# A residual linear layer with adapters: half of the outputs of 28 row blocks computed by Strassen's scheme, the stack product in bf16

## The diff under test

Row blocks 4 to 31 are taken in 14 pairs for outs 1024-2047. For a pair, x and V are 2 x 2 blocks (two row blocks by two halves of the contraction; those halves by two 512-wide halves of the outs), and seven products of 24 matmuls (`seven`) take the place of four tiles of 48. Four of V's operands are sums of blocks, built once while `p4` runs its eight tiles (`t_build` on VectorE, `t_three` on GpSimd, high parts by `t_his` on ScalarE). Four of x's operands are sums S1 to S4, built for every pair by VectorE (`prep_s1` to `prep_s4`) with ScalarE making the high parts. VectorE adds the products up from PSUM into SBUF (five additions), ScalarE rescales rows, GpSimd scales columns and stores. `p3` does outs 0-1023 only, `p4` batch 0 only, and all 32 blocks are kept in DRAM.

The stack holds three bf16 parts instead of two fp32 parts: 99 rows instead of 66.

```diff
...
-    STACK = 4 * RANK + 2
+    STACK = 6 * RANK + 3
...
-    g_dram = nc.dram_tensor("g_stack", (BATCHES, 4 * RANK, OUTS), F32).ap()
-    gb_dram = nc.dram_tensor("bias_stack", (2, OUTS), F32).ap()
...
+    g_dram = nc.dram_tensor("g_stack", (BATCHES, 6 * RANK, OUTS), BF16).ap()
+    gb_dram = nc.dram_tensor("bias_stack", (3, OUTS), BF16).ap()
...
-        p3 = Phase(FB + NB, BATCHES - FB - NB, (0, 1, 2, 3), p2.after(), 0)
-        p4 = Phase(0, FB + NB, (2, 3), p3.after(), 0)
+        p3 = Phase(FB + NB, BATCHES - FB - NB, (0, 1), p2.after(), 0)
+        p4 = Phase(0, 1, (2, 3), p3.after(), 0)
...
+        KEPT_EACH = 1 + (BLOCKS - FIRST) // 2
+        G_ROWS = (0, 1, 2, 0, 1, 0)
+        G_STORES = len(G_ROWS)
...
-            for dup in range(2):
-                for part, src in enumerate(parts):
-                    r0 = (2 * part + dup) * RANK
-                    eng.dma_start(g_dram[:, r0:r0 + RANK, cols], src.bitcast(F32)).then_inc(g_out, 16)
...
+            for row, part in enumerate(G_ROWS):
+                r0 = row * RANK
+                eng.dma_start(g_dram[:, r0:r0 + RANK, cols], parts[part]).then_inc(g_out, 16)
...
+                sp.wait_ge(kept[slot], 32 * KEPT_EACH)
+            for j in range(PER_BATCH):
+                sp.wait_ge(tile_done, p4.n0 + (j - 1) * p4.c + 1)
+                sp.dma_start(xt[:, j % 2].rearrange("p s k c -> p (s k c)"), xt_dram[j]).then_inc(back_in[j % 2], 16)
+                sp.dma_start(t_t[:, j % 2, :], tt_dram[j]).then_inc(back_in[j % 2], 16)
...
+            sp.wait_ge(tile_done, p4.n0 + 1)
+            for i, pair in enumerate(STR):
+                a, b = 2 * pair, 2 * pair + 1
+                if i >= 2:
+                    sp.wait_ge(prod, done(i - 2, P3_DONE))
+                sp.dma_start(a21_s4[i % 2], part(b, 0)).then_inc(a21_in[i % 2], 16)
+                sp.dma_start(t_t[:, t_slot(i, 0), :], tt_dram[a]).then_inc(ts_in[i % 2], 16)
+                sp.dma_start(t_t[:, t_slot(i, 1), :], tt_dram[b]).then_inc(ts_in[i % 2], 16)
+                if i:
+                    sp.wait_ge(prod, done(i - 1, P4_DONE))
+                    sp.wait_ge(prep_step, prepd(i - 1, S2_AT + 2))
+                sp.dma_start(a22, part(b, KB // 2)).then_inc(a22_in, 16)
+                if i:
+                    sp.wait_ge(prod, done(i - 1, P1_DONE))
+                    sp.wait_ge(prep_step, prepd(i - 1, S1_AT + 2))
+                sp.dma_start(a11, part(a, 0)).then_inc(a11_in, 16)
+                if i:
+                    sp.wait_ge(prod, done(i - 1, P2_DONE))
+                    sp.wait_ge(prep_step, prepd(i - 1, S3_AT + 2))
+                sp.dma_start(a12, part(a, KB // 2)).then_inc(a12_in, 16)
...
+                f3 = xf[:, 3]
+                if k == 0:
+                    pool.wait_ge(tile_done, p4.n0 + 1)
+                pool.tensor_tensor(f3, b_part(0, 1, 1, k), b_part(0, 0, 1, k), ALU.subtract).then_inc(tb_pool, 1)
+                pool.wait_ge(tb_pool, TB_POOL * k + 1)
+                pool.tensor_tensor(f3, f3, b_part(1, 1, 1, k), ALU.add).then_inc(tb_pool, 1)
+                pool.wait_ge(tb_pool, TB_POOL * k + 2)
+                pool.tensor_tensor(f3, f3, b_part(1, 0, 1, k), ALU.subtract).then_inc(tb_pool, 1)
+                pool.wait_ge(tb_hi, 4 * k + 4)
+                pool.tensor_tensor(t_parts_v[:, 2, 1, k], f3, t_parts_v[:, 2, 0, k], ALU.subtract).then_inc(tb_pool, 1)
...
+            def store_pair(i, kind, row, col, sbuf, waited, count):
+                cols = slice(HALF + col * TILE, HALF + (col + 1) * TILE)
+                own = sbuf[:, i % 2]
+                pool.wait_ge(waited, count)
+                pool.tensor_tensor(own, own, v_inv[:, cols], ALU.mult).then_inc(pair_mult, 1)
+                pool.wait_ge(pair_mult, 4 * i + kind + 1)
+                pool.dma_start(out_v[2 * (i + STR.start) + row, :, cols], own).then_inc(pair_out_free[kind][i % 2], 16)
...
+                store_pair(i, 0, 1, 1, y_sb, scaled, 3 * i + 1)
+                store_pair(i, 1, 1, 0, w_sb, scaled, 3 * i + 2)
+                store_pair(i, 2, 0, 0, o_sb, c11_ready, i + 1)
+                store_pair(i, 3, 0, 1, u_sb, scaled, 3 * i + 3)
...
                 for t in range(ph.tiles):
+                    t_his(t)
                     tile_out(ph, it, t)
...
+            def t_his(k):
+                for n, (which, f, ready, at) in enumerate(((0, 0, tb_step, TB_DVE * k + 3),
+                                                           (1, 1, tb_step, TB_DVE * k + 5),
+                                                           (3, 2, tb_step, TB_DVE * k + 7),
+                                                           (2, 3, tb_pool, TB_POOL * k + 3))):
+                    act.wait_ge(ready, at)
+                    act.activation(t_parts_v[:, which, 0, k], xf[:, f], ACT.Copy).then_inc(tb_hi, 1)
...
+            def strassen_act():
+                def s_his(i, dst, at, first, free):
+                    for j in range(2):
+                        act.wait_ge(prep_step, prepd(i, at + j))
+                        if j == 0 and i and free:
+                            act.wait_ge(prod, done(i - 1, free))
+                        act.activation(quarter(dst, 0, j), f_tile(first + j), ACT.Copy).then_inc(s_hi, 1)
+                def negate(i):
...
+                def rescale(i, ready, sbuf, row):
+                    act.wait_ge(evac, evacd(i, ready))
+                    blk = 2 * (i + STR.start) + row
+                    own = sbuf[:, i % 2]
+                    act.activation(own, own, ACT.Copy, scale=x_inv[:, blk:blk + 1]).then_inc(scaled, 1)
...
+                for i in range(len(STR)):
+                    more = i + 1 < len(STR)
+                    half = i % 2
+                    if more:
+                        prep_first(i + 1)
+                    act.wait_ge(prod, done(i, P1_DONE))
+                    if i >= 2:
+                        act.wait_ge(pair_out_free[3][half], 16 * (i // 2))
+                    act.activation(u_sb[:, half], acc_a[:], ACT.Copy).then_inc(p1_copied, 1)
+                    if more:
+                        s_his(i + 1, s2, 11, 0, P6_DONE)
+                    rescale(i, C22_OK, y_sb, 1)
+                    rescale(i, C21_OK, w_sb, 1)
+                    act.wait_ge(prod, done(i, P2_DONE))
+                    if i >= 2:
+                        act.wait_ge(pair_out_free[2][half], 16 * (i // 2))
+                    blk = 2 * (i + STR.start)
+                    act.activation(o_sb[:, half], acc_a[:], ACT.Copy, scale=x_inv[:, blk:blk + 1]).then_inc(c11_ready, 1)
+                    if more:
+                        s_his(i + 1, s3, 17, 2, P7_DONE)
+                    rescale(i, C12_OK, u_sb, 0)
+                    if more:
+                        s_his(i + 1, a21_s4[(i + 1) % 2], 23, 2, None)
...
+                dve.tensor_copy(t_st[:, 6 * RANK:STACK], x_sc[:, slot, 0:1].to_broadcast([P, 3]))
+                dve.drain()
+                dve.tensor_tensor(t_rest[:], t_f[:], t_st[:, 0:RANK], ALU.subtract)
+                dve.drain()
+                dve.tensor_copy(t_st[:, 3 * RANK:5 * RANK].rearrange("p (u r) -> p u r", u=2), twice)
+                dve.drain()
+                dve.tensor_tensor(t_st[:, 5 * RANK:6 * RANK], t_rest[:], t_st[:, 3 * RANK:4 * RANK],
                                   ALU.subtract).then_inc(t_split, 1)
...
+            def t_build(k):
...
+                if k == 0:
+                    dve.wait_ge(tile_done, p4.n0 + 1)
+                dve.tensor_tensor(f0, b_part(0, 0, 1, k), b_part(0, 0, 0, k), ALU.subtract).then_inc(tb_step, 1)
+                dve.tensor_tensor(f1, b_part(1, 0, 1, k), b_part(1, 0, 0, k), ALU.subtract).then_inc(tb_step, 1)
+                dve.wait_ge(tb_step, at(2))
+                dve.tensor_tensor(f0, f0, f1, ALU.add).then_inc(tb_step, 1)
+                dve.wait_ge(tb_step, at(3))
+                dve.tensor_tensor(f1, b_part(0, 1, 1, k), b_part(1, 1, 1, k), ALU.add).then_inc(tb_step, 1)
+                dve.wait_ge(tb_step, at(4))
+                dve.tensor_tensor(f1, f1, f0, ALU.subtract).then_inc(tb_step, 1)
+                dve.tensor_tensor(f2, b_part(0, 1, 0, k), b_part(1, 1, 0, k), ALU.add).then_inc(tb_step, 1)
+                dve.wait_ge(tb_step, at(6))
+                dve.tensor_tensor(f2, f2, f1, ALU.subtract).then_inc(tb_step, 1)
+                for n, which in enumerate((0, 1, 3)):
+                    dve.wait_ge(tb_hi, 4 * k + n + 1)
+                    if n == 2:
+                        dve.wait_ge(tb_step, at(7))
+                    dve.tensor_tensor(t_parts_v[:, which, 1, k], xf[:, n], t_parts_v[:, which, 0, k],
+                                      ALU.subtract).then_inc(tb_step, 1)
+                dve.wait_ge(tb_step, at(TB_DVE))
...
+            def prep_s1(i):
+                a21 = a21_s4[i % 2]
+                dve.wait_ge(a21_in[i % 2], 16 * (i // 2 + 1))
+                dve.wait_ge(a22_in, 16 * (i + 1))
+                if i:
```

(227 more changed lines are left out.)

170 lines of the change are left out of this document (104 added, 66 removed).

## The computation

```python
def _L0_cond_ref(x, A, B, adapter_ids):          # SCALING = 1
    B_req, A_req = B[adapter_ids], A[adapter_ids]
    Bx = jnp.einsum('bni,bri->bnr', x, B_req)
    return jnp.einsum('bnr,bor->bno', Bx, A_req)

def _L1_cond_ref(x, weight, bias, scale, wq, wscale, wzp, bq, bscale, bzp):
    dW = jnp.einsum('i,ijk->jk', scale * wscale, wq.astype(f32)) + jnp.dot(scale, wzp.astype(f32))
    W = weight + dW
    db = jnp.einsum('i,ij->j', scale * bscale, bq.astype(f32)) + jnp.dot(scale, bzp.astype(f32))
    return jnp.einsum('bsi,oi->bso', x, W) + (bias + db)

# x (8, 512, 2048) f32; A (64, 2048, 16), B (64, 16, 2048); wq (8, 2048, 2048) int32; weight (2048, 2048)
x = x + _L0_cond_ref(x, L0_cond_A, L0_cond_B, itok_B_4_50)
return x + _L1_cond_ref(x, L1_cond_weight, L1_cond_bias, condB_scale, ...)
```

## The kernel as it stood

| what | before |
|---|---|
| median of 3 runs | 1724.65 us (1721.84 to 1728.89) |
| the profiled execution | span 1730.4 us |
| TensorE matmul, busy | 1570.5 us (91%) |
| VectorE, busy | 552.6 us (32%) |
| ScalarE, busy | 433.4 us (25%) |
| GpSimd, busy | 283.3 us (16%) |
| DMA | 285.89 MB, mean 165 GB/s |
| chain that ended last | TensorE 69%, DMA 15%, VectorE 5% |

### Profiler output for the unedited kernel

One profiled execution on the slowest core, in us unless ns is written; L12 is line 12 of the kernel. 1 busy time (PEld: TensorE's weight loads), 2 busy tenths in 40 slices (PEclk: granted clock), 3 DMA queues, 4 the chain that ended last, 5 costly groups with the idle time before them and its releaser, 6 DMA issues.

```text
span 1730.4 us, 23928 instructions
## 1 busy us (share of the span) xinstructions
PE 1570.5 (91%) x9268; PEld 872.0 (50%) x9268; DVE 552.6 (32%) x1020; ACT 433.4 (25%) x676; POOL 283.3 (16%) x375
## 2 busy tenths in 40 slices
PE   0436898899999999999999999999999999999996
PEld 0435787786545555555444444444444444444443
DVE  2887877515656676666101111100000000000000
ACT  1554422322444444444122222210000000000000
POOL 0000120222111121211111121111111212121211
PEclk9658899999999999999999999999999999999999
DMA  9888888845778887877211111101222222222220
GB/s 223 312 322 309 282 299 304 319 155 210 270 240 309 305 297 266 271 281 277 74 43 49 49 65 49 49 23 65 89 80 80 79 76 81 74 81 74 81 74 24
DMA packets 90257, 285.89 MB, mean 165 GB/s; under 512 B 27770, under 2 KB 34202, under 8 KB 77522
## 3 DMA queue, kind: packets, MB, share of 16 engines
q1 hardware_dynamic: 62474, 182.24, 31.2%
q10 hardware_dynamic: 14088, 63.84, 9.9%
q0 software_dynamic: 13632, 38.94, 6.2%
HBM read 219.14 MB, written 65.84 MB: 165 GB/s over the span
## 4 chain that ended last, share of the span: by engine, by line
PE 69%; DMA 15%; DVE 5%; issue 4%; ACT 3%; SPq 2%; ACTq 1%; DVEq 1%; POOL 0%; POOLq 0%
PE acc L986 56%; DMA wq_sb<-in_wq 8%; PE acc L970 6%; PE tr L885 3%; DMA x_nat<-in_x 3%; DVE v_nat L710 2%; PE g_ps L903 2%; ACT junk L468 2%; PE acc L991 1%; DMA g_stack<-g_lo 1%; DVE half L710 1%; SPq L328 1%; DMA g_st<-bias_stack 1%; DMA ids_sb<-in_ids 1%; PE misc L913 1%
## 5 line engine op out<-in xcount | busy, mean ns | idle before, releaser
L986 PE MATMUL acc<-half,xt 128*128 128x512 f16 x3072 | 676.5, 379 | 0.0
L986 PE MATMUL acc<-vt,xt 128*128 128x512 f16 x2304 | 528.5, 380 | 0.0
L986 PEld LDWEIGHTS acc<-half,xt 128*128 128x128 f16 x3072 | 295.4, 98 | 360.6 <-issue 16.3
L986 PEld LDWEIGHTS acc<-vt,xt 128*128 128x128 f16 x2304 | 222.3, 98 | 240.7 <-issue 8.8
L398 POOL TENSOR_TENSOR out_sb<-out_sb,v_inv 128x512 f32<-128x512 f32 (+1 forms) x144 | 156.5, 1087 | 1103.2 <-ACT out_sb L533 1103.0
L533 ACT ACTIVATE out_sb<-acc,x_sc 128x512 f32<-128x512 f32 (+1 forms) x144 | 92.0, 639 | 787.0 <-PE acc L991 690.0
L710 DVE SCALAR_TENSOR_TENSOR v_nat<-wq_sb,coef,v_nat 128x1024 f32<-128x1024 int32 x192 | 246.8, 1310 | 70.3 <-DMA wq_sb<-in_wq 68.1
L970 PE MATMUL acc<-vt,half 128*128 128x256 f16 x1152 | 135.3, 280 | 4.9 <-ACT out_sb L533 4.9
L690 DVE TENSOR_TENSOR xt<-tr,xt 128x512 f16<-128x512 f32 x104 | 69.5, 686 | 208.4 <-ACT xt L475 208.4
L970 PEld LDWEIGHTS acc<-vt,half 128*128 128x128 f16 x1152 | 114.7, 101 | 21.6 <-ACT out_sb L533 5.7
L475 ACT ACTIVATE xt<-tr 128x512 f16<-128x512 f32 x104 | 60.1, 597 | 170.9 <-PE tr L885 170.9
(11 more groups left out here) (115 smaller groups left out, 770.4 us busy)
## 6 DMA issues: line engine op xcount, KB each, us to landing
wq_sb<-in_wq SPq DMA_DIRECT2D x256, 512.0 KB, 6.5
x_nat<-in_x ACTq DMA_DIRECT2D x29, 1024.0 KB, 7.0
out<-out_sb POOLq DMA_DIRECT2D x112, 256.0 KB, 2.7
xt<-xt_parts SPq DMA_DIRECT2D x24, 1024.0 KB
xt_parts<-xt ACTq DMA_DIRECT2D x18, 1024.0 KB
v_nat<-in_weight SPq DMA_DIRECT2D x12, 1024.0 KB, 5.3
xt_parts<-half ACTq DMA_DIRECT2D x6, 1024.0 KB
half<-in_weight SPq DMA_DIRECT2D x4, 1024.0 KB, 7.3
```

The lines of the kernel that those rows point to most:

```text
L986: pe.matmul(bank[:], xt[:, slot, px, k, :], vt[half][:, pv, k, col:col + TILE], start=(k == 0 and s == 0), stop=False)
```

## Forecast, written ahead of the run

TensorE alone was taken to set the pace where the change acts. From 1724.65 us, 92 saved (80 from pairs, 12 from other tiles) and 11 added in charges gave 1644 us, between 1630 and 1664.

## Measured

The kernel now needs 2.9% less time.

| | before | after |
|---|---|---|
| median | 1725.47 us (1721.84 to 1728.89) | 1675.18 us (1674.61 to 1678.20) |
| ratio | | 0.9714, 95% interval 0.9686 to 0.9741 |
| span of the profiled execution | 1730.4 us | 1673.1 us |
| from the last matmul ahead of `p3` to the span's end | 885.2 us | 821.0 us |

The change saves 50.3 us, where 81 were forecast; 1675.18 lies above the range (1630 to 1664). The median of before is over four executions, that of the forecast (1724.65) over the first three of them. The last row of the table is the part that the change was aimed at. It is the span less the start of the last matmul into `g_ps` (845.2 before, 852.1 after), and 64.2 us shorter. So about 14 of them are given back ahead of `p3` (50.3 against 64.2).

The account below looks back on a forecast made before the run.

Parts of the forecast that it names:

- the sums of x, the five additions and the rescaling: In the pairs: added work goes to idle engines; VectorE's some 25 us per pair fits under TensorE's 36.7 us.
- The feared other side: Slower kernel: VectorE's in-order queue leaves 10 us of preparation open per pair, pair 46.7 us, about 1785 us; slower: 0.04.
- priced at 21 for the operations and 25 with waits: VectorE per pair: 26 additions and subtractions and five evacuations at 686 ns, 21 us; some 25 with waits for ScalarE.
- the price of a stack product: On TensorE: fp32 stack product about 0.42 us, bf16 estimated at 0.21 us, like an fp16 matmul of 0.212 us.
- 80 us from the pairs: Fourteen pairs fall from 42.4 us to 36.7 us each, 173 x 0.212, saving 14 x 5.7 = 80 us.
- 12 us from the other tiles: The 56 remaining full tiles save about 0.21 us each in their stack product, 12 us.
- The wait ahead of the first pair: Behind `p4`: 3 us charged for the first pair, whose S1 must follow the last of V's sums.
- reloading x: 2 us charged for reloading x into `p4` right behind `p3`.
- GpSimd's share: In `p4`: four more GpSimd operations per 10.4 us tile, about 7 us in all, called tight.
- The price of 686 ns: VectorE's additions, subtractions and evacuations were priced at 686 ns each.
- longer splits and more stores: In the part before `p2`: 5 us charged for longer splits and more stack stores.
- The tail: At the kernel's end: 1 to 2 us charged for a longer tail.

## Review

### Why the forecast was right in direction and 31 us too low

**What made the kernel 50 us faster is what was forecast, in its mechanism.** TensorE alone set the pace where the change acts, and 168 matmuls for a pair of blocks in place of 192, with five stack products instead of four, cut a pair from 42.42 (four tiles, 10.605 us each in the mean) to 37.35 us. Over 14 pairs that is 71 us. In the 518 us of the pairs TensorE was busy throughout at full clock, so the sums of x, the five additions and the rescaling were hidden as the forecast said. The feared other side, 10 us of preparation left open in every pair, did not come at all. VectorE worked about 24 us per pair, priced at 21 for the operations and 25 with waits. That this fits is in part luck, for the 3 us above 21 are not waits but operations that ran longer than priced, above all one group of additions:

```profile
L1144 DVE TENSOR_TENSOR xf<-xf 128x512 f32<-128x512 f32 x56 | 83.9, 1537 | 0.0
```

The 18 of them that met no GpSimd operation averaged 0.68 us, the 38 others 1.94. Within a pair of 37.35 us that cost nothing; in `p4` the same effect did, as told below.

**The step that failed is the price of a stack product.** The forecast read 0.42 us for the fp32 one (its tiles are declared `F32R`, float32r) from the gap between its start and the next matmul's, left 0.212 us for a matmul, and so expected 80 us from the pairs and 12 us from the other tiles. The matmul ahead of the stack product, in the timeline of before:

```profile
1419.13 0.38 PE L986 MATMUL acc<-half,xt 128*128 128x512 f16 x1
```

It starts 0.02 us before the stack product's record, which stands at 1419.15 us. So the gap of 0.42 us holds a matmul as well. Matmul starts within that tile lie 0.2159 us apart (44 of them in 9.50 us), 48 take 10.36 us, and the fp32 stack product costs 10.60 - 10.36 = 0.24 us against 0.216 in bf16. At 0.2159 us for each of its 173 matmuls a pair is 37.35 us, as measured, where the forecast had 36.7. With the bf16 stack alone the old kernel's tile took 10.58 us instead of 10.60, and its time did not move (1728.26 against 1726.78 us). So the pairs brought 71 us instead of 80 and the other tiles about 1 instead of 12: 20 of the missing 31 us. On TensorE the bf16 stack is worth nearly nothing.

The Trainium skill, page "TensorE: Matmul & The Clock Gate", section "Wait — 56ns, not 53.3ns?", gives 215.7 ns from start to start for matmuls of 512 columns at the 2.4 GHz clock. The trace agrees, 215.9 ns at a granted clock of 1.00.

**The wait ahead of the first pair was foreseen, but too small.** The forecast charged 3 us for it and 2 for reloading x, and called GpSimd's share tight. It cost 10.3 us: 7.89 us of waiting, and 2.4 us more in the product behind it, at a mean granted clock of 0.67, a mix of 1.2 and 2.4 GHz: its matmuls start 0.43 us apart in the first half and 0.216 in the second. The reload cost nothing. The cause is that VectorE and GpSimd slowed each other while the sums of V were built. One step of the sums took 11.46 us beside a tile of 10.58, so TensorE was done first. In the first step, with GpSimd not yet at its sums, two of the same operations took 0.69 us each:

```profile
1040.98 0.69 DVE L1083 TENSOR_TENSOR xf<-half 128x512 f32<-128x512 f16 x1 [19.25 <-PE acc L1301]
...
1043.87 0.69 DVE L1088 TENSOR_TENSOR xf<-half 128x512 f32<-128x512 f16 x1
```

The two engines in the last step, in the same timeline:

```profile
1120.37 1.56 POOL L538 TENSOR_TENSOR vt<-xf,vt 128x512 f16<-128x512 f32 x1 [3.14 <-ACT vt L798]
1120.94 1.53 DVE L1083 TENSOR_TENSOR xf<-half 128x512 f32<-128x512 f16 x1
1121.88 1.60 POOL L477 TENSOR_TENSOR out_sb<-out_sb,v_inv 128x512 f32<-128x512 f32 x1
1122.39 1.64 DVE L1084 TENSOR_TENSOR xf<-half 128x512 f32<-128x512 f16 x1
...
1124.07 2.04 DVE L1086 TENSOR_TENSOR xf<-xf 128x512 f32<-128x512 f32 x1
1124.39 1.17 POOL L532 TENSOR_TENSOR xf<-half 128x512 f32<-128x512 f16 x1
```

Each VectorE operation ends about 0.55 us, most of its own 0.69, after the GpSimd operation that ran when it began (1122.47 after 1121.93, 1124.03 after 1123.48): the two take turns. With all of V's sums on VectorE its operations averaged 0.68 to 0.91 us, a step 10.0 to 10.1 us, the wait 0.98 us, and the time fell from 1675.18 to 1667.70 us. The price of 686 ns was right for VectorE alone and wrong beside GpSimd. The Trainium skill, page "SBUF — State Buffer", section "SBUF: two separate sides", states that a VectorE operation with two SBUF inputs and a GpSimd operation that reads SBUF shut each other out for whole instructions. The trace agrees, 0.69 us alone and 1.5 to 2.0 beside GpSimd.

**The third stack part cost about 14 us ahead of `p3`, not 5.** The forecast charged 5 us for longer splits and more stores. The third bf16 part means more VectorE operations, six stores instead of four for every piece of the stack and more rows to load back, in the stretch in which the eight int32 matrices stream in. With the third part left out, and nothing else changed, the kernel took 1660.65 us, 14.5 less, with TensorE's work from `p3` on the same to 0.1 us; in the profiles `p2` then began 9.5 us earlier and `p3` 13.8. Which of these costs it is open: with two parts and two added stores the time was 1667.51 us, in runs from 1660.41 to 1672.23. Open too is why the three-part stack alone, in the old kernel, lost only about 5 us in this stretch (1728.26 less 881.6 us from `p3` on, against 1726.78 less 885.2).

The account, by traces: 71.0 us from the pairs, 0.6 from the other tiles and 2.8 from a wait for the stack that the start of `p3` no longer has, which was not forecast, less 10.3 behind `p4`, is 64.1 us from `p3` on; 64.2 were measured. The 14 us ahead of `p3` are what separates this from the 50.3 us of the medians, and leaving out the third part gave about as much back. The tail, charged 1.5 us, did not change (14.3 and 14.4 us from the last stack product to the end).

### What to carry to other kernels

Price an instruction by the pitch of a whole repeating group less that of its neighbours, not by the gap behind its recorded start: here the gap of 0.42 us held a second matmul, and 20 us of forecast with it. Work shared out between two "idle" engines wasn't free here, where the two were VectorE and GpSimd on SBUF data: giving all of it to VectorE was faster. A change of number format on a fully busy engine may be paid for in a quite different stretch, where its parts are made.

### What the runs showed of the hardware that was not expected

A 128x512 VectorE operation on two SBUF operands took 0.69 us alone and 1.5 to 2.0 us beside GpSimd; GpSimd's multiplication of that size took 1.15 us with VectorE idle and up to 1.60 us beside it. After 8 us with TensorE idle the next 24 matmuls took 7.60 us instead of 5.18, at a mean granted clock of 0.67; behind a wait of 0.98 us they took 5.18. An fp32 stack product (`F32R` tiles) of 66 rows and 512 columns held TensorE for 0.24 us, only 0.03 more than the 99-row bf16 one, though its record lasts 0.58 us against 0.38.
